# Attention scores as fp32 matmuls over 64 rows, the two key halves on the two row halves of TensorE's array

## What was changed

The scores become one fp32 matmul for each half of the keys, over 64 rows: the first half of the keys takes rows 0 to 63 of the array, the second rows 64 to 127, and each writes a PSUM bank of its own. The fp32 factors u and xx stand on both row halves. DVE's part of making u (`u_low`), and in the second attention DVE's `x_low` and ACT's `u_low`, go; ACT's copy of u alone frees misc. In the first attention x keeps its high and low parts, but only for making u, and ACT makes one more copy of x per half and batch. ACT's bias step writes into `cat` and no longer waits for the half before, and DVE's `leaky` works in place. Since the slot of x has to be a constant in the new score matmul, TensorE's loop over batches goes in pairs, and the last two heads of a batch are code of their own.

```diff
-                self.u = sb(f"u{tag}", [P, F, N], F32R, ctx=ctx)
-                self.xx_h = sb(f"xx_h{tag}", [P, F, N], F32R, ctx=ctx)
-                self.xx_l = sb(f"xx_l{tag}", [P, F, N], F32R, ctx=ctx)
+                self.u = sb(f"u{tag}", [P, F, N], ctx=ctx)
+                self.xx = sb(f"xx{tag}", [P, F, N], ctx=ctx)
...
                 pe.wait_ge(self.s_used, g + 1)
-                rows = self.u[:, slot, j * P:(j + 1) * P]
                 for half in range(2):
-                    hs = slice(half * HN, (half + 1) * HN)
-                    nc.tensor.matmul(self.s_ps[j % 2][:, hs], rows, self.xx_h[:, xx, hs], start=True, stop=False)
-                    ins = nc.tensor.matmul(self.s_ps[j % 2][:, hs], rows, self.xx_l[:, xx, hs], start=False,
-                                           stop=True)
+                    own, hs = slice(half * C, (half + 1) * C), slice(half * HN, (half + 1) * HN)
+                    ins = nc.tensor.matmul(self.s_ps[j % 2][:, hs], self.u[own, slot, j * P:(j + 1) * P],
+                                           self.xx[own, xx, hs], start=True, stop=True)
                 ins.then_inc(self.s_ok, 1)
...
+                xx_h = sb("xx_h", [P, 2, N], F32R, ctx=ctx)
+                xx_l = sb("xx_l", [P, 2, N], F32R, ctx=ctx)
...
-                biased = sb("biased", [P, HN], ctx=ctx)
...
-                    with pe.Fori(0, B) as b:
-                        turn_x(pe, xx_use(b), b + 2)
-                        with pe.Fori(0, H // 2) as i:
-                            for s in range(2):
-                                p = H * b + 2 * i + s
-                                at = base(b, i, s)
-                                xx = b % 2
-                                xx_next = xx if s == 0 else ((4 * b + i + 1) // 4) % 2
-                                for j in range(T):
-                                    g = T * p + j
...
+                    def head_pair(b, c, i, last):
+
+                        for s in range(2):
+                            p = H * b + 2 * i + s
+                            at = base(b, i, s)
+                            xx_next = 1 - c if s and last else c
+                            for j in range(T):
+                                g = T * p + j
+                                att.turn(pe, j, g)
+                                if j < 5:
+                                    att.scores(pe, s, c, j + 3, g + 3)
+                                else:
+                                    att.scores(pe, 1 - s, xx_next, j - 5, g + 3)
...
+                    with pe.Fori(0, B // 2) as pair:
+                        for c in range(2):
+                            b = 2 * pair + c
+                            turn_x(pe, xx_use(b), b + 2)
+                            with pe.Fori(0, H // 2 - 1) as i:
+                                head_pair(b, c, i, False)
+                            head_pair(b, c, H // 2 - 1, True)
...
                 def u_part(a, use, slot, k):
                     a.wait_ge(misc_ok, use + 1)
-                    nc.scalar.activation(att.u[:, slot, halves(k)], misc[:], ACT.Copy, scale=-1.0).then_inc(u_high, 1)
+                    nc.scalar.activation(att.u[:, slot, halves(k)], misc[:], ACT.Copy, scale=-1.0)\
+                        .then_inc(misc_used, 1)
+
+                def keep_x(a, slot, k):
+                    nc.scalar.activation(att.xx[:, slot, halves(k)], misc[:], ACT.Copy)
+                    nc.scalar.activation(xx_h[:, slot, halves(k)], misc[:], ACT.Copy).then_inc(xx_high, 1)
...
                 def add_bias(a, p, use, half):
-                    if half:
-                        a.wait_ge(cat_ok, 2 * p + 1)
                     a.wait_ge(misc_ok, use + 1)
-                    nc.scalar.activation(biased[:], misc[:], ACT.Identity, bias=w_now[:, HID:HID + 1])\
+                    nc.scalar.activation(cat[:, halves(half)], misc[:], ACT.Identity, bias=w_now[:, HID:HID + 1])\
                         .then_inc(misc_used, 1)
 
...
-                def u_low(v, count, slot, k):
-                    v.wait_ge(u_high, count)
-                    nc.vector.scalar_tensor_tensor(out=att.u[C:P, slot, halves(k)], in0=misc[C:P, :], scalar=-1.0,
-                                                   in1=att.u[C:P, slot, halves(k)].bitcast(F32), op0=ALU.mult,
-                                                   op1=ALU.subtract).then_inc(misc_used, 1)
...
-                                    if j in (6, 7):
-                                        u_low(v, 2 * p + j - 3, 1 - s, j - 6)
...
                                     if j == 5:
-                                        pe.wait_ge(u_ok, 2 * p + 4)
+                                        pe.wait_ge(misc_used, at + X[1] + 2)
                                     att.scores(pe, 1 - s, 1 - s, j - 5, g + 3)
...
-                def x_high(a, use, slot, k):
+                def keep_x(a, use, slot, k):
                     a.wait_ge(misc_ok, use + 1)
-                    nc.scalar.activation(att.u[0:C, slot, halves(k)], misc[0:C, :], ACT.Copy, scale=-1.0)
-                    nc.scalar.activation(att.xx_h[:, slot, halves(k)], misc[:], ACT.Copy).then_inc(xx_high, 1)
-
-                def u_low(a, use, slot, k):
-                    a.wait_ge(misc_used, use + 2)
-                    nc.scalar.activation(att.u[C:P, slot, halves(k)], att.xx_l[C:P, slot, halves(k)].bitcast(F32),
-                                         ACT.Copy, scale=-1.0).then_inc(u_ok, 1)
+                    nc.scalar.activation(att.u[:, slot, halves(k)], misc[:], ACT.Copy, scale=-1.0)
+                    nc.scalar.activation(att.xx[:, slot, halves(k)], misc[:], ACT.Copy).then_inc(misc_used, 1)
...
-                    def x_low(count, slot, k):
-                        v.wait_ge(xx_high, count)
-                        nc.vector.tensor_tensor(att.xx_l[:, slot, halves(k)], misc[:],
-                                                att.xx_h[:, slot, halves(k)].bitcast(F32), ALU.subtract)\
-                            .then_inc(misc_used, 1)
```

More of the change, by code:

```diff
@@ L64, in build_kernel @@
         act = sb("act", [P, T, B, C])
-        emb_s = sb("emb_s", [P, T, D])
         ident = sb("ident", [P, P])
@@ L969, in heads @@
                 ones_r = sb("ones_r", [P, P], F32R, ctx=ctx)
-                biased = sb("biased", [P, HN], ctx=ctx)
                 part = sb("part", [P, HN], ctx=ctx)
-                (batch_ok, values_ok, m_ok, w_ok, xx_high, u_high, diag_ok, cat_ok, proj_ok, zeroed,
+                (batch_ok, values_ok, m_ok, w_ok, xx_high, diag_ok, cat_ok, proj_ok, zeroed,
                  diag_steps) = sems(
-                    ctx, "batch_ok", "values_ok", "m_ok", "w_ok", "xx_high", "u_high", "diag_ok", "cat_ok",
+                    ctx, "batch_ok", "values_ok", "m_ok", "w_ok", "xx_high", "diag_ok", "cat_ok",
                     "proj_ok", "zeroed_h", "diag_steps")
@@ L1010, in make_u @@
                     pe.wait_ge(misc_used, use + 1)
-                    nc.tensor.matmul(misc[:], m_now[:], att.xx_h[:, xx, halves(k)], start=True, stop=False)
-                    nc.tensor.matmul(misc[:], m_now[:], att.xx_l[:, xx, halves(k)], start=False, stop=True)\
+                    nc.tensor.matmul(misc[:], m_now[:], xx_h[:, xx, halves(k)], start=True, stop=False)
+                    nc.tensor.matmul(misc[:], m_now[:], xx_l[:, xx, halves(k)], start=False, stop=True)\
                         .then_inc(misc_ok, 1)
@@ new lines, in head_pair @@
+                    def head_pair(b, c, i, last):
[10 more added lines that the diff above has]
+                                    att.scores(pe, 1 - s, xx_next, j - 5, g + 3)
+                                if j < 4:
+                                    att.mix_values(pe, 1 - s, 1, j, 2 * p, T * p - 1)
+                                else:
+                                    if j == 4:
+                                        pe.wait_ge(values_ok, p + 1)
+                                    att.mix_values(pe, s, 0, j - 4, 2 * p + 1, T * p + 3)
+                                if j in SPREAD:
+                                    spread(pe, p, at, j // 4)
+                                elif j in CAT:
+                                    head_out(pe, p, at, j // 4)
+                                elif j in U:
+                                    make_u(pe, at + j, j - 2, xx_next, p + 2)
+                                elif j == 7:
+                                    project(pe, p, at, w_now[:, HID + 1:])
@@ L1109, in _ @@
                         a.wait_ge(misc_ok, k + 1)
-                        nc.scalar.activation(att.xx_h[:, 0, halves(k)], misc[:], ACT.Copy).then_inc(xx_high, 1)
+                        keep_x(a, 0, k)
                     for k in range(2):
@@ L1118, in _ @@
                             wait_apart(a, misc_ok, xx_use(b) + k + 1)
-                            nc.scalar.activation(att.xx_h[:, (b + 1) % 2, halves(k)], misc[:], ACT.Copy)\
```

(32 more changed lines are left out.)

## What the kernel has to compute

```python
def gat_layer(x, graph, W, b):
    h = x @ W
    s = jnp.einsum('bnd,bmd->bnm', h, h) * graph
    s = jnp.where(s == 0.0, NEG_INF, s)
    a = jax.nn.softmax(s, axis=2)
    return jnp.einsum('bnm,bmd->bnd', a, h) + b
...
heads = jax.vmap(lambda W, b: gat_layer(flow_x, graph, W, b))(Wh, bh)
...
x = jax.nn.leaky_relu(cat, negative_slope=0.01)
out = gat_layer(x, graph, W_out, b_out)
return jax.nn.leaky_relu(out, negative_slope=0.01)
```

## Baseline

| what | us |
|---|---|
| median of 3 timed runs (2913.58 to 2914.42) | 2913.61 |
| the profiled execution's own time | 2912.07 |
| its span in the profile | 2910.3 |
| PE busy, of the span | 2637.8 (91%) |
| DVE busy | 2438.4 (84%) |
| ACT busy | 1846.8 (63%) |
| POOL busy | 679.1 (23%) |

### Profiler output for the unedited kernel

The page is one execution under the profiler, slowest core; times in us unless marked ns, Lnnn a source line. Parts: engine busy times, 40 slices in busy tenths (PEclk is TensorE's granted clock), DMA queues, the critical chain, the costliest instruction groups (busy, mean ns, idle before and its releaser), DMA issues. The chain is left out here.

```text
span 2910.3 us, 44985 instructions
## 1 busy us (share of the span) xinstructions
PE 2637.8 (91%) x13002; PEld 1583.4 (54%) x13002; DVE 2438.4 (84%) x3800; ACT 1846.8 (63%) x3291; POOL 679.1 (23%) x777
## 2 busy tenths in 40 slices
PE   5989956899999999999989999998998998899598
PEld 4855535455455555555545555555555554555277
DVE  4267765799999899999999989999998997899822
ACT  4321142577677777767767767776777776677543
POOL 1000010333333333333323333332333333000100
PEclk9989978899999999999999999999999999999899
DMA  4000000000000000000000000000000000000001
GB/s 104 0 15 0 0 0 0 1 0 0 0 0 0 0 0 0 0 0 0 0 0 0 0 0 0 0 0 0 0 0 0 0 0 0 1 0 0 0 0 29
DMA packets 26300, 11.05 MB, mean 4 GB/s; under 512 B 23704, under 2 KB 25248, under 8 KB 26272
## 3 DMA queue, kind: packets, MB, share of 16 engines
q1 hardware_dynamic: 26272, 10.69, 1.6%
HBM read 8.59 MB, written 2.10 MB: 4 GB/s over the span
## 5 line engine op out<-in xcount | busy, mean ns | idle before, releaser
L935 ACT ACTIVATE scoreh<-scoreh,lowh 128x1024 f32<-128x1024 f32 x513 | 591.5, 1153 | 345.8 <-DVE lowh L922 336.9
L922 DVE CUSTOM_DVE_ANT_0 scoreh<-scoreh,zeroh 128x1024 f32<-128x1024 f32 x513 | 687.0, 1339 | 0.0
L912 DVE TENSOR_TENSOR scoreh<-s_psh,adjs 128x1024 f32<-128x1024 f32 x514 | 625.9, 1218 | 45.0 <-PE s_psh L882 41.0
L892 PEld LDWEIGHTS turnedh<-ident,scoreh 128*128 128x128 f32 x4096 | 469.0, 141 | 264.4 <-ACT prob_th L945 187.6
L892 PE MATMUL turnedh<-ident,scoreh 128*128 128x128 f32 x4096 | 544.0, 276 | 52.4 <-ACT prob_th L945 52.4
L902 PE MATMUL o_psh<-prob_th,valuesh 128*64 128x512 f32 x2064 | 558.0, 620 | 0.6 <-ACT o_raw L1092 0.6
L945 ACT ACTIVATE prob_th<-turnedh 128x512 f32<-128x512 f32 x1024 | 547.0, 586 | 0.0
L881 PE MATMUL s_psh<-xx_hh,uh 128*128 (+1 forms) x1030 | 452.7, 440 | 1.4 <-DVE uh L1229 1.4
L882 PE MATMUL s_psh<-xx_lh,uh 128*128 (+1 forms) x1030 | 408.2, 396 | 0.0
L917 DVE TENSOR_SCALAR zeroh<-scoreh 128x1024 f32<-128x1024 f32 x514 | 363.4, 707 | 0.1
L1162 POOL TENSOR_TENSOR diag<-ident,rinv_split 128x512 fp32r<-128x512 f32 x260 | 274.2, 1076 | 18.6
(11 more groups left out here) (200 smaller groups left out, 3824.7 us busy)
## 6 DMA issues: line engine op xcount, KB each, us to landing
adjs<-in_adj SPq DMA_DIRECT2D x8, 512.0 KB, 7.3
res<-in_x SPq DMA_DIRECT2D x8, 256.0 KB, 5.0
out<-res SPq DMA_DIRECT2D x8, 256.0 KB, 2.6
w_heads<-in_L_gnn_Wh SPq DMA_DIRECT2D x2, 256.0 KB
w_rows<-in_L_gnn_weight SPq DMA_DIRECT2D x1, 512.0 KB, 4.7
w_rows<-in_L_gnn_weight SPq DMA_DIRECT2D x2, 256.0 KB, 5.7
wh_rows<-in_L_gnn_Wh SPq DMA_DIRECT2D x1, 256.0 KB
w_heads<-in_L_gnn_W_out SPq DMA_DIRECT2D x1, 256.0 KB
```

What stands on the lines that cost most here:

```text
L892: ins = nc.tensor.transpose(self.turned[k][:, m * P:(m + 1) * P], self.score[:, j % 4, c:c + P], ident[:])
L912: nc.vector.tensor_tensor(self.score[:, j % 4, :], self.s_ps[j % 2][:], adjs[:, j, :], ALU.mult)\
L922: nc.vector.tensor_tensor_reduce(self.score[:, j % 4, :], self.score[:, j % 4, :], self.zero[:, j % 2, :], 1.0, 3.0e38, ALU.add, ALU.min, ...
L935: nc.scalar.activation(self.score[:, j % 4, :], self.score[:, j % 4, :], ACT.Exp, scale=-1.0, bias=self.low[:, slot, j:j + 1], accum_out=s ...
```

## A guess before measuring

It took TensorE (1746 of 1820 us busy) and VectorE (1732) as nearly full, TensorE's own floor remaining the limit; 40 us from waits, 20 from shorter scores and 5 from the second attention gave 2914 - 65, about 2849 us, range 2790 to 2908.

## Timing with the edit

The kernel after takes 2943.91 us (median of 4 runs, 2942.79 to 2945.3) against 2914.02 us for the kernel before beside it: a ratio of 1.01, 95% interval 1.0087 to 1.0112. It is 30 us slower, outside the range given.

The account below looks back on a forecast made before the run.

Parts of the forecast that it names:

- TensorE gains 0 to 0.1 us per tile: First attention's scores: new ones cost about 1.01 to 1.11 us against 1.11, gaining 0 to 50 us over 512 tiles.
- The term that it put at a gain of 20 us: First attention on TensorE: shorter scores were to take 20 us off the kernel time.
- The strongest rival, row halves that do not overlap: Score matmuls run one after the other, 0.96 us each; 576 tiles add 460 us, kernel about 3330 us; chance of slower 0.20.
- 40 us from the closed waits: First attention: without u_low VectorE gets slack and u is ready one operation earlier, so TensorE's closed waits save 40 us.
- TensorE's 74 idle us: TensorE's idle time in an 1820 us stretch of the first attention before the change; most of it should close.
- 5 us from the second attention: Second attention: it sheds the same kind of work, which was to save 5 us.

## Review

### Why the prediction was wrong

**Main cause.** The kernel is 30 us slower because TensorE, the fullest engine, starts the scores 0.174 us later behind the transposes in every score tile of 128 queries by 1024 keys (0.966 against 0.792 us from the first transpose, medians), since the array now changes from 128 rows to 64 there. Over the 512 tiles of the first attention that is 89 us; the scores, 0.041 us shorter from their start to that of the values, give back 21 us, so TensorE loses 68 us net; the relief of VectorE gives back about 40 us. With the old fp32r scores over 128 rows and VectorE's relief alone (the low part of u left out) the kernel took 2871.97 us; with the change whole it takes 2943.91. Of the 9.27 us per batch between these two, 9.17 lie in these two distances, so the new form of the scores costs about 72 us.

**That it is the shape.** With four fp32r matmuls per half of the keys over 64 rows the scores start after 0.966 us as well; with fp32 matmuls over all 128 rows they start after 0.873 us, the pace of the eight transposes, 0.109 us each. Of the 0.174 us, 0.093 are thus a gap that the change of shape opens, and 0.081 an early start of the old fp32r matmuls, which took as much longer for the first of them. Between the start of the transposes and that of the values a tile went from 0.792 + 1.100 = 1.892 us to 0.966 + 1.059 = 2.025 us. With the 64-column value matmuls put behind the transposes the gap was there too (0.967 us). The Trainium skill says, on the page "TensorEngine Tiling (Array Packing)", section "Key Properties", that a change of the tiling mode drains TensorE; the traces agree that such a change costs time, and put a gap of 0.093 us on it behind these transposes. The page gives no time for it.

**The gap is half of what the entry costs.** Behind the change the first weight load starts 2 ns ahead of its matmul, and the second round of score instructions follows the first after 0.533 us. Where fp32 scores over all 128 rows follow the transposes, the load starts 0.108 us ahead and the next instruction follows after 0.432 us. So another 0.10 us per tile goes inside the scores, as it would if the load, no longer hidden behind the transposes, were paid there; that it is the load is read from these starts, and no run changes it alone. Without these losses the new scores are the shorter ones: two rounds at 0.429 us make 0.86 us, four old matmuls at 0.231 us make 0.92. The saving of 0.07 us per tile is real, and the entry, 0.09 + 0.10 us, costs about three times as much.

**"TensorE gains 0 to 0.1 us per tile": the step that failed.** The prediction priced the new scores from their start to the start of the values, 1.01 to 1.11 us, and they measure 1.06. What it left out is the distance ahead of them: it took the entry into the new shape as free. The term that it put at a gain of 20 us was a loss of 68 us (512 x 0.133, from the start of the transposes to that of the values). The trace of before held a hint: the values' matmuls take 1.009 us to the next start where the shape changes behind them, and 0.909 us ahead of a job in the same shape. The old step changed shape twice (into the values' 64 columns and back), the new one three times.

**The strongest rival, row halves that do not overlap, did not come about.** The two score matmuls start 0.007 us apart, and both halves take 1.06 us where fp32 scores over all rows, one after the other, take 1.81 us. Its price was about right, in part by luck: scores one after the other over 128 rows, the nearest form that was run, took 3315.49 us, where the prediction gave 3330. They took 1.81 us and not twice 0.96, and started 0.08 us later than the old ones, which the prediction did not count. The Trainium skill, "TensorE: Matmul & The Clock Gate", Part 3, gives starts about 4 ns apart for matmuls on different row groups; here it was 7 ns in fp32 and 3 to 6 ns in fp32r.

**"40 us from the closed waits" was right.** VectorE's relief by itself is worth 40 us (2871.97 us against 2912.15 for the kernel before beside it): TensorE's waits for ScalarE's copies of the transposed tiles, 67 in 1820 us, fell to 7. Not most of TensorE's 74 idle us there closed but about half, in that run as in the kernel after. Whether VectorE's shorter load or the earlier release of misc, the PSUM buffer of the small jobs, did it was not separated. The extra copies of x and the split loop cost next to nothing (0.3 us per batch at its boundary).

**"5 us from the second attention"** was 2.6 us: from its first score matmul to its last it went from 246.0 to 243.4 us.

### What to carry to other kernels

Price a matmul in a part of the array with its neighbours: count the changes of shape (full, row halves, column halves) in a step, and look up in a trace the distance from the start of the work ahead to the start of the new work, not only the duration of the work itself. Packing two matmuls side by side was sound here, 1.06 us in place of 1.81, but the form it replaced needed hardly more (0.92 us at its matmuls' own pace against 0.86) and had no change of shape on its way in. When one change is meant to relieve two full engines, try the parts apart: the part on VectorE alone was worth 1.4% and came without the loss, though the run that shows it leaves out the low part of u.

### What the runs showed of the hardware

- An fp32r matmul over 128 rows starts 0.03 us behind the start of the last of eight fp32 transposes (0.792 - 7 x 0.109), an fp32 one 0.11 us behind, and a matmul in a row or column half 0.20 us behind.
- On halves of the array, eight fp32r matmuls over 64 rows (1.126 us to the values' start) were slower than two fp32 ones, which stand as four instructions (1.059 us).
- Two fp32 matmuls on column halves take 0.909 us to the next start in the same shape and 1.009 us where the shape changes.
- The lead of a weight load over its matmul and the delay of the next instruction add up to about the same, 106 to 112 ns: for the scores, with 128-column weights, 2 ns ahead and 104 ns late (fp32, 64 rows), 27 ahead and 85 late (fp32r, 128 rows), 108 ahead and 3 late (fp32, 128 rows). With the values' 64-column weights it was 2 ns ahead and 51 late.
